# Key stacks laid out by dimension then part, earlier loads of queries and first stacks, and separate fetches of two expert weights

### Which function is being tuned?

```python
# cross-attention of layer l, x (256 x 256), context (4096 x 256)
q = split_heads(layernorm(x) @ Wq + bq)      # layers 2, 3: biases; layer 0: rms norm and rope; layer 1: layer norm of heads
k = split_heads(context @ Wk + bk)
v = split_heads(context @ Wv)
p = softmax(scale * q @ k.T)                 # layer 3: over the 32 largest of each row alone
x = x + merge_heads(p @ v) @ Wo + bo

# feed-forward part of layer 2, expert e on its 64 chosen rows
y = gelu(rows[e] @ w1[e]) @ w2[e]            # w1: 256 x 1024, w2: 1024 x 256
x = x + put_back(gate[e] * y)
```

### What does the change do?

The key parts in DRAM are ordered by head, dimension, part, where they were ordered by head, part, dimension; one transfer stores an item's three parts, where three did. The rows of a key stack and of a query stack follow that order, and the queries' stack is filled by three transfers that repeat a part. The rows of ones come by a transfer from a small tile of ones. The queries' load is issued from SyncE inside the first block, after the queries' stores have landed. In layers 2 and 3 the ones and the first two key stacks are loaded in the first block too; in layers 0 and 1 keys and ones are loaded in the second block as before. In layer 2's feed-forward part up-weights and down-weights have semaphores of their own: the up-weights of pair p are fetched when pair p - 2 has been widened, its down-weights when pair p - 2 has been narrowed.

```diff
 def stack_keys(eng, dst, kd, h, landed):
     row = 0
     for parts in (3, 2, 1):
-        eng.dma_start(dst[row:row + parts * HD, :], kd[h, 0:parts, :, :]).then_inc(*landed.step(16))
+        eng.dma_start(dst[row:row + parts * HD, :], kd[h, :, 0:parts, :]).then_inc(*landed.step(16))
         row += parts * HD
...
+class Keys:
+    def fetch(self, sp):
+        h = self.fetched
+        stack_keys(sp, self.of(h), self.kd, h, self.landed[h % self.ring])
+        self.fetched += 1
...
+    def ones(self, sp):
+        rows = self.ks.shape[0] - STACK
+        sp.dma_start(self.ks[STACK:STACK + rows, :, :].rearrange("p r (c b) -> p (r c) b", b=BANK),
+                     self.core.unit_rows[0:rows, :].unsqueeze(1).to_broadcast([rows, self.ring * S // BANK, BANK])
+                     ).then_inc(*self.ones_landed.step(16))
...
 def stack_queries(eng, qs, qd, landed):
-    for i in range(SLOTS):
-        eng.dma_start(qs[i * HD:(i + 1) * HD, :, :], qd[Q_PART[i]]).then_inc(*landed.step(16))
+    row = 0
+    for part, times in enumerate((3, 2, 1)):
+        eng.dma_start(qs[row:row + times * HD, :, :].rearrange("p h q -> p (h q)"),
+                      qd[part].rearrange("d h q -> d (h q)").unsqueeze(1).to_broadcast([HD, times, NH * T])).then_inc(*landed.step(16))
+        row += times * HD
...
 # split_columns (layers 2 and 3), SyncE; norm_and_split (layers 0 and 1) gets the queries' part alone
+                keys.ones(sp)
+                landed = lambda i: stored[i % RING].reached(stores_by(i, RING))
+                half = DT + (len(items) - DT) // DT
                 for i, (_, store, j, width, _) in enumerate(items):
                     sp.wait_ge(*rest.reached(i + 1))
-                    for k in range(PARTS):
-                        sp.dma_start(store(k, j), part[:, k, i % RING, 0:width]).then_inc(*stored[i % RING].step(16))
+                    for dst, src in store(j, part[:, :, i % RING, 0:width]):
+                        sp.dma_start(dst, src).then_inc(*stored[i % RING].step(16))
+                    if i == DT + 1:
+                        for q in range(DT):
+                            sp.wait_ge(*landed(q))
+                        queries.fetch(sp)
+                    if i == half + 1:
+                        for k in range(half - RING, half):
+                            sp.wait_ge(*landed(k))
+                    if i > half and keys.fetched < EARLY:
+                        keys.fetch(sp)
                 for c in stored:
                     sp.wait_ge(c.sem, c.count)
+                sp.wait_ge(*queries.all_in())
...
 # exponentials, and largest in like manner
-                pe.wait_ge(*queries_in.reached(16 * SLOTS))
...
-                stack_queries(act, qs, qd, queries_in)
...
-                nc.gpsimd.memset(ks[STACK:STACK + ROWS_M, :, :], 1.0).then_inc(*ones_in.step())
-                pool.wait_ge(*ones_in.reached(1))
...
 # cross
-        def store_k(j, i):
+        def store_k(i, parts):
             f, c = divmod(i, S // BANK)
-            return kd[f * 8:(f + 1) * 8, j, :, c * BANK:(c + 1) * BANK]
+            return [(kd[f * 8:(f + 1) * 8, :, :, c * BANK:(c + 1) * BANK].rearrange("h d p c -> (h d) p c"), parts)]
...
 # chosen_experts (layer 2), SyncE
-                for e in range(weights.buffers, E):
-                    sp.wait_ge(*down.reached((e - weights.buffers) // SIDE + 1))
-                    weights.fetch(sp, e)
+                held = weights.buffers // SIDE
+                for p in range(held, NP):
+                    sp.wait_ge(*up.reached(p - held + 1))
+                    for e in range(p * SIDE, (p + 1) * SIDE):
+                        weights.fetch_wide(sp, e)
+                    sp.wait_ge(*down.reached(p - held + 1))
+                    for e in range(p * SIDE, (p + 1) * SIDE):
+                        weights.fetch_narrow(sp, e)
...
-                        pe.wait_ge(*weights.arrived(e))
+                        pe.wait_ge(*weights.wide_arrived(e))
...
                 def narrow(p):
+                    for e in range(p * SIDE, (p + 1) * SIDE):
+                        pe.wait_ge(*weights.narrow_arrived(e))
                     pe.wait_ge(*moved.reached(p + 1))
...
-        core.key_parts = nc.dram_tensor("key_parts", [NH, PARTS, HD, S], BF16).ap()
+        core.key_parts = nc.dram_tensor("key_parts", [NH, HD, PARTS, S], BF16).ap()
```

More of the change, by code:

```diff
@@ L808, in __init__ @@
         self.down = sb("down_w", [P, buffers, F // P, D])
-        self.pairs = [(dst, src) for dst, src in ((self.up, w1), (self.gated, w3), (self.down, w2)) if dst is not None]
-        self.landed = [core.counter(f"expert_landed{i}") for i in range(buffers)]
-        self.since = [c.count for c in self.landed]
+        self.wide = [(dst, src) for dst, src in ((self.up, w1), (self.gated, w3)) if dst is not None]
+        self.narrow = [(self.down, w2)]
+        self.wide_in, self.narrow_in = ([core.counter(f"{x}_landed{i}") for i in range(buffers)] for x in ("wide", "narrow"))
+        self.wide_since, self.narrow_since = ([c.count for c in x] for x in (self.wide_in, self.narrow_in))
     def issue(self, sp):
@@ L1519, in stack_keys, with __init__, of, arrived @@
     for parts in (3, 2, 1):
-        eng.dma_start(dst[row:row + parts * HD, :], kd[h, 0:parts, :, :]).then_inc(*landed.step(16))
+        eng.dma_start(dst[row:row + parts * HD, :], kd[h, :, 0:parts, :]).then_inc(*landed.step(16))
         row += parts * HD
 STACK_DMAS = 3
+class Keys:
+    def __init__(self, core, ks, kd, ring):
+        self.core, self.ks, self.kd, self.ring, self.fetched = core, ks, kd, ring, 0
+        self.ones_landed = core.counter("ones_landed")
+        self.landed = [core.counter(f"stack_in{i}") for i in range(ring)]
+        self.since = [c.count for c in self.landed]
+    def fetch(self, sp):
+        h = self.fetched
+        stack_keys(sp, self.of(h), self.kd, h, self.landed[h % self.ring])
+        self.fetched += 1
+    def of(self, h):
+        return self.ks[:, h % self.ring, :]
+    def arrived(self, h):
+        return self.landed[h % self.ring].reached(16 * STACK_DMAS * (h // self.ring + 1), since=self.since[h % self.ring])
+    def ones(self, sp):
[3 more added lines that the diff above has]
+                     ).then_inc(*self.ones_landed.step(16))
+    def ones_in(self):
+        assert self.ones_landed.count > 0
+        return self.ones_landed.sem, self.ones_landed.count
+class Queries:
+    def __init__(self, core, qd, copies):
+        self.qd, self.copies, self.landed = qd, copies, core.counter("queries_in")
+    def fetch(self, sp):
+        for qs in self.copies:
+            stack_queries(sp, qs, self.qd, self.landed)
+    def all_in(self):
+        return self.landed.sem, self.landed.count
 def start_context(core, sp, src):
@@ L1618 @@
 LATE = 16
+RING = 5
+LARGEST_RING = 4
+EARLY = 2
 class Values:
@@ L1666, in exponentials @@
     STEPS = NH * GROUPS
-    RING = 5
     AFTER = 4
     LEAD = PER_HEAD + AFTER + 2
[L1670 to L1673, removed]
+    shifted, weighed, mixed, scored, topped, best, parted, turned, placed, out_ = (core.counter(x) for x in (
+        "shifted", "weighed", "mixed", "scored", "topped", "best", "parted", "turned", "placed", "put"))
+    here = keys.fetched > 0
     waiting = min(values.early + WAITING, ST)
@@ L1684, in _ @@
             def _(sp):
-                for h in range(NH):
-                    if h == 1:
-                        sp.wait_ge(*queries_in.reached(16 * SLOTS))
+                for h in range(keys.fetched, NH):
                     if h >= RING:
                         sp.wait_ge(*shifted.reached((h - RING + 1) * GROUPS))
-                    stack_keys(sp, ks[:, h % RING, :], kd, h, stack_in[h % RING])
+                    keys.fetch(sp)
+                    if h == 0:
+                        keys.ones(sp)
                 core.spare.fetch_weights(sp)
@@ L1932, in norm_and_split @@
     H = HD // 2
-    jobs = [(core.xnT, w["q"], 0, TT, rotation and rotation[0], lambda j, f: store_q(j, f))]
+    jobs = [(core.xnT, w["q"], 0, TT, rotation and rotation[0], store_q)]
     jobs += [(core.ctxT, w["k"], c * STEP, STEP, rotation and rotation[1],
-              lambda j, f, c=c: store_k(j, f * (ST // STEP) + c)) for c in range(ST // STEP)]
+              lambda f, parts, c=c: store_k(f * (ST // STEP) + c, parts)) for c in range(ST // STEP)]
     N = len(jobs)
@@ L2294, in _ @@
                 def _(sp):
-                    for h in range(NH):
-                        if h == 1:
-                            sp.wait_ge(*again_in.reached(16 * SLOTS))
+                    for h in range(keys.fetched, NH):
                         if h >= RING:
                             sp.wait_ge(*shifted.reached((h - RING + 1) * GROUPS))
-                        stack_keys(sp, ks[:, h % RING, :], kd, h, stack_in[h % RING])
+                        keys.fetch(sp)
                 @block.tensor
```

124 lines of the change are left out of this document (73 added, 51 removed).

### Where does the old version spend its time?

The page is one execution under the profiler, slowest core; times in us unless marked ns, Lnnn a source line. Parts: engine busy times, 40 slices in busy tenths (PEclk is TensorE's granted clock), DMA queues, the critical chain, the costliest instruction groups (busy, mean ns, idle before and its releaser), DMA issues. The chain is left out here.

```text
span 2211.3 us, 32607 instructions
## 1 busy us (share of the span) xinstructions
PE 1804.0 (82%) x11841; PEld 1048.9 (47%) x11884; DVE 1323.0 (60%) x3420; ACT 1001.3 (45%) x1491; POOL 261.7 (12%) x500
## 2 busy tenths in 40 slices
PE   4659998887199997899949998766489999956499
PEld 3534444565134445688713443533134444424388
DVE  3958885558488863322358885332578888627400
ACT  1436665424446662111235665311257777724232
POOL 2550000002410000000030000000212212200000
PEclk9879999999579996799978999888779999967599
DMA  4153320001443301144163230423622122000142
GB/s 129 45 140 66 65 56 1 20 17 36 129 86 69 67 1 48 51 168 158 65 167 76 58 63 1 172 77 110 161 47 44 30 44 44 2 3 1 66 163 81
DMA packets 97649, 156.36 MB, mean 71 GB/s; under 512 B 19669, under 2 KB 80936, under 8 KB 90859
## 3 DMA queue, kind: packets, MB, share of 16 engines
q1 hardware_dynamic: 96523, 150.28, 25.2%
q10 hardware_dynamic: 960, 3.93, 1.2%
HBM read 127.18 MB, written 27.00 MB: 70 GB/s over the span
## 5 line engine op out<-in xcount | busy, mean ns | idle before, releaser
L2480 DVE MAX8 I-17030cand<-psum 128x8 f32<-128x128 f32 x1024 | 232.4, 288 | 63.2 <-PE psum L2311 59.4
L1800 DVE TENSOR_REDUCE I-6556pm<-psum 128x1 f32<-128x512 f32 x256 | 172.7, 691 | 48.1 <-PE psum L1701 44.3
L1800 DVE TENSOR_REDUCE I-1130pm<-psum 128x1 f32<-128x512 f32 x256 | 172.4, 690 | 46.7 <-PE psum L1701 43.6
L1800 DVE TENSOR_REDUCE I-12269pm<-psum 128x1 f32<-128x512 f32 x256 | 172.7, 691 | 43.8 <-PE psum L1701 40.0
L2396 ACT ACTIVATE I-17028penalty<-psum 128x1024 bf16<-128x1024 f32 x128 | 131.0, 1023 | 120.9 <-PE psum L2332 120.1
L1775 ACT ACTIVATE I-6554pT<-psum 128x1024 f32<-128x1024 f32 x128 | 131.0, 1023 | 89.8 <-PE psum L1725 89.4
L1775 ACT ACTIVATE I-12267pT<-psum 128x1024 f32<-128x1024 f32 x128 | 131.0, 1023 | 89.0 <-PE psum L1725 88.6
L1775 ACT ACTIVATE I-1128pT<-psum 128x1024 f32<-128x1024 f32 x128 | 130.9, 1023 | 62.7 <-PE psum L1725 62.2
L2403 ACT ACTIVATE I-17029p<-psum 128x1024 f32<-128x1024 f32 x128 | 130.4, 1019 | 1.8 <-PE psum L2349 1.5
L1701 PE MATMUL psum<-I-6553ks,I-6552qs 96*128 96x512 bf16 x256 | 104.1, 409 | 33.2 <-DMA I-6552qs<-query_parts 31.2
L1701 PE MATMUL psum<-I-12266ks,I-12265qs 96*128 96x512 bf16 x256 | 104.1, 409 | 29.0 <-DMA I-12265qs<-query_parts 27.0
(11 more groups left out here) (646 smaller groups left out, 3330.9 us busy)
## 6 DMA issues: line engine op xcount, KB each, us to landing
I-15580up_w<-in_L_ffn_w SPq DMA_DIRECT2D x8, 1024.0 KB, 9.2
I-15581down_w<-in_L_ffn_w SPq DMA_DIRECT2D x8, 1024.0 KB, 11.3
I-29922up_w<-in_L_ffn_w SPq DMA_DIRECT2D x8, 1024.0 KB, 5.0
I-29923down_w<-in_L_ffn_w SPq DMA_DIRECT2D x8, 1024.0 KB, 7.6
I-10764up_w<-in_L_ffn_w1T SPq DMA_DIRECT2D x8, 896.0 KB, 4.7
I-10765gated_w<-in_L_ffn_w3T SPq DMA_DIRECT2D x8, 896.0 KB, 7.5
I-10766down_w<-in_L_ffn_w2T SPq DMA_DIRECT2D x8, 896.0 KB, 9.5
key_parts<-I-268part SPq DMA_DIRECT2D x48, 128.0 KB
```

Source lines behind the costliest of these rows:

```text
L1800: nc.vector.tensor_reduce(pm[:, h % 2, t, c:c + 1], core.bank[4 + r % 2], AX.X, ALU.max).then_inc(*topped.step())
L2480: last = nc.vector.max(ranks[:, c * IN_TILE + u, :], sets[:, u])
```

### How fast was the old version?

| what | value |
|---|---|
| median of 3 runs | 2210.41 us (2205.13 to 2218.6) |
| profiled execution: time, span | 2213.08 us, 2211.3 us |
| busy share of the span: TensorE, VectorE, ScalarE, GpSimd | 82%, 60%, 45%, 12% |
| granted TensorE clock, mean over the span | 0.888 of full speed |
| DMA, mean over the span | 71 GB/s, 156.36 MB |

### What happened to the run time?

The kernel now needs 3.1% less time.

| what | before | after |
|---|---|---|
| median | 2208.23 us (4 runs, 2205.13 to 2218.6) | 2141.36 us (4 runs, 2138.97 to 2147.0) |
| profiled execution: time, span | 2213.08, 2211.3 us | 2138.97, 2137.2 us |
| busy share: TensorE, VectorE, ScalarE, GpSimd | 82%, 60%, 45%, 12% | 84%, 62%, 47%, 9% |
| granted TensorE clock | 0.888 | 0.903 |
| DMA | 71 GB/s, 156.36 MB | 73 GB/s, 156.85 MB |

The ratio is 0.9693, with a 95% interval of 0.9654 to 0.9731: 66.9 us less by the medians.

A forecast was written before the change was run, and what follows sets the result against it. TensorE bounds the kernel at large, but where the change acts it waits for transfers. Terms 24 + 17 + 16 + 16 + 3 = 76 us, from 2210 to 2134 us, rounded to 2138 us for delayed stores; range 2112 to 2168 us.

The forecast's parts named there:

- The experts: Layer 2's experts: four weight transfers begin too late, 26.0 us of waits; fetching up-weights earlier saves 24 us.
- The waits at the first score: TensorE's 31.2, 27.0 and 29.0 us waits, layers 1 to 3, shrink by 17, 16 and 16 us; layer 0's by 3.
- A tail of 8 us: End of the first block: last split, last store and its landing, estimated at 8 us of each wait, which stays.
- The stores: First blocks: queries and two key stacks share transfers with stores; 3 and 5 us allowed in layers 2 and 3.
- The way to the slower side: Merged stores, 16 in each of four layers, 5.7 us each: 91 us a layer, kernel near 2335 us; slower 0.02.

### Why was the prediction right, and where only its sum was?

The prediction was 2138 us, within 2112 to 2168 us; measured were 2141.36 us. The main causes of the 66.9 us are two. The up-weights of layer 2's experts are fetched earlier: with that part alone undone the kernel took 2170.11 us, 28.8 us more by the medians and 26.1 us more in the stage itself. And the key stores go at about twice the rate where they run alone: with three stores an item and an unused row behind each head in DRAM, so that the 128 rows of a store no longer lay at one even stride, the kernel took 2170.76 us, where the same three stores at an even stride took 2144.99 us, 25.8 us less. The prediction had the first cause and missed the second; its time came out within 4 us by luck as well, as said below.

- **The experts, 24 us predicted.** Right in mechanism and size. TensorE had stood 13.00 and 12.98 us ahead of the up-weights of the third and the fourth pair of experts, for four transfers each that began only when the down-weights of two pairs earlier were done with; now the third pair does not wait and the fourth waits 3.36 us (1 to 3 us had been allowed). The stage shrank by 23.7 us.
- **The waits at the first score, 17, 16 and 16 us predicted in layers 1 to 3, 3 us in layer 0.** Measured 12.2, 14.4, 10.9 and 7.4 us: 44.9 us where 52 had been summed. The step that failed is the split of those waits. A tail of 8 us (the last split, the last store and its landing) was estimated for the first block, from no row; in layer 3 it was 15.1 us of the 29.0 (projection's end at 1566.4 us, second block from 1581.53 us), and the loads that were to disappear only 13.9 us; in layer 2 it was 14.7 us, and the loads 12.4 us.
- **The stores.** The prediction held that queries and stacks among the stores would only delay them, by 3 and 5 us and a few more in rounding. They do delay them: after the change ScalarE waits 11.4 us in layer 3 for stores behind other transfers (7.4 us before, for stores alone), and moving the queries' load back to the second block changed layer 3's time from the keys' projection to the first score by 0.6 us. What it missed is that the stores themselves were slow, and that the new order makes them faster. Near the end of layer 3's first block, where stores run alone, the DMA engines were half busy at about 190 GB/s before the change, and run at about 380 GB/s after it. That pays for the early loads: with an unused row behind each head, so with slow stores and every load still early, layer 3 took 56.3 us from the keys' projection to the first score, against 56.6 us before the change and 45.8 us after it. TensorE then stood 21.18 and 21.44 us between the keys' projection and the first score in layers 2 and 3, nearly all of it the first block's tail; with the fast stores it stands 12.66 and 13.75 us, not far under the tails of 14.7 and 15.1 us before, since the early loads now lie among the stores.
- **So two errors nearly cancelled, which is luck.** The loads were worth less than predicted, and the stores, booked as a small loss, were the larger gain: with slow stores and every load as early as in the change, the first scores of layers 0 to 3 come 1.6, 5.9, 3.6 and 0.3 us sooner than before, 11.4 us in all, and with the fast stores 44.9 us.
- **What gave little.** Leaving out the early key stacks cost 5.1 us (2146.49 us), and fetching the queries in the second block 4.7 us by the medians (2146.08 us), 12.0 us by the first scores of layers 1 to 3 in its profiled execution; neither median stands clear of the scatter. Storing an item by three transfers where one does it cost nothing that could be resolved (2144.99 us). The stacks' loads, which the order was named for, land in 4.6 to 5.7 us where they took 4.5 to 5.9 us.
- **The way to the slower side,** merged stores at 5.7 us each in a row, did not come: they overlap, and landed 2.9 to 7.3 us after issue in the median of a layer.

Why the order matters to a store: in the old one a store's far side is 8 heads, each with 16 rows, at two different strides; in the new one the 128 rows have one stride. With the two strides the share of the DMA engines stays at 0.53 to 0.55 while stores run alone, with the one stride it comes near 1.0. The Trainium skill, page "DMA: Bandwidth & Descriptors", section "Why a DMA increments its semaphore by 16 and not by 1", says that a transfer is spread over the largest number of engines, up to 16, that divides the slowest dimension of both its sides: 8 of 16 for 8 heads, 16 for 128 rows. The trace agrees in the share, about half and near 1.0; which engines worked no view shows. That 8 heads of 16 rows at an even stride count as 128 rows is read from the runs: the kernel with three stores and the one with the unused row write their stores alike as 8 heads of 16 rows, and the stride, with the addresses that follow from it, is all that parts them.

With the keys ordered by part again and the queries' load repeating a part along an outermost dimension of 3 or 2, the share fell to 0.24 to 0.25, one stall took 23.9 us, and the kernel 2197.32 us; in that order but with 16 rows outermost in the queries' load instead it took 2171.63 us. The Trainium skill, the same page, section "Rules for kernel authors", says that a leading repeat of c copies confines a transfer to at most c engines. The trace is near that: 3 of 16 engines would be a share of 0.19, and key stores were under way beside the load.

What stays open: the ones by transfer were not undone alone, the six narrow loads of the queries were not put back in the new order, and the 5.5 us by which the spans differ beyond the five stages were not traced to a cause.

### What carries over to other kernels?

When a queue of transfers runs late, read the share of the DMA engines in a stretch where it runs alone: a plateau well under full with work waiting is a sign that the shape of the access spreads over too few engines; here another order of the buffer in DRAM, at the same bytes and pieces, doubled the rate. Split a wait into the block before it and the loads behind it before pricing an earlier load, since an early load among stores that are already late only moves the wait. And when one part of a change is undone, see that the edit does not alter the shape of another transfer on the way.

### What did the runs show of the hardware?

- Stores of 128 KB in pieces of 1 KB ran at about 190 GB/s with the DMA engines busy for about half (mean share 0.55), and at about 380 GB/s with a share near 1.0, for a difference of one unused row per 16 in DRAM.
- Issue did not bind SyncE's queue, as had been thought when the experiments were planned: with three transfers an item at an even stride it issued 15 of them in 7.63 us in layer 2 (0.51 us each), where 48 had taken 31.59 us before the change (0.66 us each).
- Loads were dearer for the engines than spread stores, which moved about 380 GB/s at a like share: with queries and a key stack on their way (1585 to 1590 us, before the change) the engines were 0.99 busy and moved 144 GB/s.
